# An adaLN transformer block on eight cores: a reordered first stage, and attention products issued in groups

## The diff under test

In the first stage VectorE no longer computes low parts, and GpSimd does all of them. The row of silu values stays in PSUM and is read from there. The value sums of a chunk share two banks instead of four, opened by a matmul of zeros, and are copied out in twos. Each of the eight query weights has its own buffer, and the loads are issued in another order. The last two turns of the own rows move into the query pieces. The last four pairs of modulation blocks move from attention into the query pieces 1 to 3, and the first maxima begin at piece 28 instead of 20. In attention the value products of tiles k and k + 1 are issued together, and the denominators of four tiles (two pairs) in one stretch.

```diff
-OWN_TURNS = (0, 0, 0, 1, 1, 1, 2, 3)
+OWN_TURNS = (0, 0, 0, 0, 0, 1, 2, 3)
+OWN_LAST = [KB - 2, KB - 1]
...
-def low_engine(ch, k):
-    return "dve" if ch and k % 2 == 0 else "pool"
...
-LATE_AT = {(ch, k): n for ch in (1, 2, 3) for k, n in zip(range(3, KB), (1, 2, 2, 2, 1))}
+LATE_AT = {(ch, k): n for ch in (1, 2, 3) for k, n in zip(range(1, KB - 1), (1, 1, 2, 2, 1, 1))}
+LATE_OWN = {1: 2, 2: 3, 3: 3}
+OWN_BANKS = (2, 3, 0, 1, 0, 1, 2, 3)
...
+DEN_STEP = (23, 33, 39, 47)
...
-EARLY_FIRST = 20
+EARLY_FIRST = 28
+TURN_PIECE = 56
...
-LATE_STEP = [NS + 5, NS + 15, NS + 25, NS + 35, 2 * NS + 8, 2 * NS + 18, 3 * NS + 8, 3 * NS + 18]
-GATE_STEP = LATE_STEP[-1] + 5
+GATE_STEP = 10
...
                 def load_wq(m):
                     if m < 2:
                         sp.wait_ge(mod_done, LEAD)
-                    elif m < WQ_BUFS:
+                    elif m < KVB + 2:
                         sp.wait_ge(tp_done, TURN_NO[NKV - 1, KB - 1] + 1)
                     else:
-                        sp.wait_ge(acc_done, KV_UNITS + m - WQ_BUFS + 1)
+                        sp.wait_ge(acc_done, KV_UNITS)
...
+                load_rope(OWN)
+                load_wq(4)
+                load_pair(LEAD + LATE_EARLY)
+                load_pair(LEAD + LATE_EARLY + 1)
                 for m in range(KVB):
+                    store(NKV - 1, m)
+                load_pair(LEAD + LATE_EARLY + 2)
+                load_wq(5)
+                load_pair(LEAD + LATE_EARLY + 3)
...
                 load_k(0)
+                store(OWN, 0)
+                load_q(0)
+                load_wq(6)
+                store(OWN, 1)
+                load_wq(7)
+                store(OWN, 2)
+                sp.wait_ge(mod_done, NPAIR)
+                load_q(1)
+                load_k(1)
...
+                    if k == 0 and a % 2 == 0:
+                        nc.tensor.matmul(acc[:, KVB + a // 2, :], zeros_b[:, 0:P], zeros_b[:, :], start=True, stop=False)
...
                 for piece, (m, k) in enumerate(Q_PIECES):
                     if m and k == 1:
                         rotate(OWN, m - 1)
+                        for _ in range(LATE_OWN.get(m, 0)):
+                            mod_late()
+                        if m == max(LATE_OWN):
+                            finish_mod()
...
                     if piece == EARLY_FIRST:
-                        pe.wait_ge(v_free, NT)
+                        pe.wait_ge(mod_done, NPAIR)
                         pe.wait_ge(h_hi, len(TURNS))
...
                     for k in range(NT):
-                        at_step = n - LAST_STEP[k] - PV_LAG
+                        at_step = n - LAST_STEP[k | 1] - PV_LAG
                         if at_step >= 0 and at_step % NS == 0 and at_step // NS < HKV:
                             products(at_step // NS, k)
                     for j in range(PAIRS):
-                        at_step = n - LAST_STEP[2 * j + 1] - DEN_LAG
+                        at_step = n - DEN_STEP[j // 2]
                         if at_step >= 0 and at_step % NS == 0 and at_step // NS < HKV:
                             denominators(at_step // NS, j)
```

More of the change, by code:

```diff
@@ L42 @@
 LATE_EARLY = 12
+MOD_LATE = LATE - LATE_EARLY
 NPAIR = LEAD + LATE
@@ L104, in rot_no @@
     return ch * KVB + m
-LATE_AT = {(ch, k): n for ch in (1, 2, 3) for k, n in zip(range(3, KB), (1, 2, 2, 2, 1))}
+LATE_AT = {(ch, k): n for ch in (1, 2, 3) for k, n in zip(range(1, KB - 1), (1, 1, 2, 2, 1, 1))}
+LATE_OWN = {1: 2, 2: 3, 3: 3}
+assert sum(LATE_AT.values()) == 2 * LATE_EARLY and sum(LATE_OWN.values()) == 2 * MOD_LATE
+OWN_BANKS = (2, 3, 0, 1, 0, 1, 2, 3)
 UNITS_PER_STEP = CH // P
@@ L163, with early_piece @@
 Q_PIECES = [(m, k) for m in range(QB) for k in range(KB)]
-EARLY_FIRST = 20
+EARLY_FIRST = 28
+TURN_PIECE = 56
+def early_piece(i):
+    turn = next(j for j, r in enumerate(EARLY) if RING[r][3] is None)
+    if i < turn:
+        return EARLY_FIRST + i * (TURN_PIECE - EARLY_FIRST) // turn
+    return TURN_PIECE + (i - turn) * (len(Q_PIECES) - TURN_PIECE) // (len(EARLY) - turn)
 def early_at(piece):
-    n = len(Q_PIECES) - EARLY_FIRST
-    j = piece - EARLY_FIRST
-    return EARLY[len(EARLY) * j // n:len(EARLY) * (j + 1) // n] if j >= 0 else []
+    return [r for i, r in enumerate(EARLY) if early_piece(i) == piece]
 RING_AT = {s: [r for r, use in enumerate(RING) if use[0] == s] for s in range(ALL_STEPS)}
@@ L286, in program @@
         wv_full = at(112 + 8, "wv_full", [P, KB, KV])
[L287 to L290, removed]
+        wq = [at(a, f"wq{i}", [P, 2, KB, P], F32R) for i, a in enumerate(WQ_AT)]
+        wq_full = [at(a + 4, f"wq_full{i}", [P, KB, P]) for i, a in enumerate(WQ_AT)]
+        pair = [at(a, f"pair{i}", [P, 2, C]) for i, a in enumerate((48, 72, 128, 136, 80, 88, 16, 24))]
         diag = at(16, "diag", [P, KB, P])
@@ L372, in program @@
         kv_in = [sem(f"kv_in{p}") for p in range(len(KV_PARTS))]
-        wq_in = [sem(f"wq_in{b}") for b in range(WQ_BUFS)]
+        wq_in = [sem(f"wq_in{b}") for b in range(QB)]
         whi_done = sem("whi_done")
@@ L595, in _ @@
                 load_pair(7)
-                load_rope(0)
-                sp.dma_start(mask_f[:, :], io["mask"]).then_inc(mask_in, 16)
                 load_pair(LEAD)
                 load_pair(LEAD + 1)
+                load_rope(0)
                 load_x(2, range(TT))
+                sp.dma_start(mask_f[:, :], io["mask"]).then_inc(mask_in, 16)
                 load_wq(0)
                 load_wq(1)
-                for m in range(KVB):
-                    store(0, m)
-                load_rope(1)
@@ L606, in _ @@
[L606 to L618, removed]
+                for ch in range(1, NKV):
+                    for m in range(KVB):
+                        store(ch - 1, m)
+                    load_rope(ch)
+                    load_pair(LEAD + 4 * ch - 2)
+                    load_pair(LEAD + 4 * ch - 1)
+                    if ch < NKV - 1:
+                        load_pair(LEAD + 4 * ch)
+                        load_x(ch + 2, range(TT))
+                        load_pair(LEAD + 4 * ch + 1)
+                    else:
+                        load_wq(2)
+                        load_wq(3)
@@ L638, in _ @@
+                load_q(0)
[6 more added lines that the diff above has]
+                load_k(1)
+                for m in range(3, QB - 2):
+                    store(OWN, m)
                 for g in range(HKV):
                     shift_rows(g)
-                    if g in (2, 3):
-                        load_pair(LEAD + LATE_EARLY + g)
-                    if g == GATE_GROUP:
+                    if g == 0:
+                        for m in range(QB - 2, QB):
+                            store(OWN, m)
+                        load_q(2)
+                        load_k(2)
+                        sp.wait_ge(scores_ready, GATE_STEP)
@@ L753, in _ @@
                     lows(turns_at(ch, k))
-                    if k == (5 if ch == 0 else 2):
+                    if k == (3 if ch == 0 else 2):
                         root(ch + 1)
[L756 to L763, removed]
+                    if ch == 1 and k in (5, 6):
+                        weight_low(KV_SPLITS + k - 5)
+                lows((OWN, k) for k in OWN_LAST)
+                weight_low(KV_SPLITS + 2)
+                low_rot(rot_no(NKV - 1, 0))
+                low_rot(rot_no(NKV - 1, 1))
+                weight_low(KV_SPLITS + 3)
+                pool.wait_ge(mod_done, LEAD + LATE_EARLY)
+                pool.wait_ge(wlo_done, KV_SPLITS + 4)
+                nc.gpsimd.memset(f32(kst[0][3 * D:3 * D + 2, :]), 1.0).then_inc(ones_done, 1)
+                pool.wait_ge(ones_done, 1)
+                for m in range(QB - 1):
+                    low_rot(rot_no(OWN, m))
+                    if m + 4 < QB:
+                        weight_low(KV_SPLITS + m + 4)
+                    if m == 4:
                         pool.wait_ge(acc_done, KV_UNITS)
-                        pool.wait_ge(mod_done, LEAD + LATE_EARLY)
-                        pool.wait_ge(wlo_done, KV_SPLITS + WQ_BUFS)
-                        for i in range(NST):
+                        pool.wait_ge(mod_done, NPAIR)
+                        pool.wait_ge(wlo_done, KV_SPLITS + QB)
+                        pool.wait_ge(q_lo, rot_no(OWN, m) + 1)
+                        for i in range(1, NST):
                             nc.gpsimd.memset(f32(kst[i][3 * D:3 * D + 2, :]), 1.0).then_inc(ones_done, 1)
                             pool.wait_ge(ones_done, i + 1)
[L770 to L773, removed]
                 low_rot(rot_no(OWN, QB - 1))
@@ L835, in modulate, with norm @@
                     nc.scalar.activation(h_full[ch % 2][:, k, :], tp[:, s % 2, :], ACT.Identity, bias=a, scale=b).then_inc(h_hi, 1)
-                def norm(ch):
+                def norm(ch, tiles):
                     act.wait_ge(offset_done, ch + 1)
-                    for a in range(TT):
+                    for a in tiles:
```

(68 more changed lines are left out.)

136 lines of the change are left out of this document (58 added, 78 removed).

## What the kernel has to compute

```python
mod = (silu(c) @ wmod).reshape(2, 6, 1, -1)          # batch 2, width 1024
sa, ca, ga, sb, cb, gb = ...                          # shift, scale and gate, twice
h = layernorm(x) * (1 + ca) + sa                      # x: 2 x 2048 x 1024, float32
Q, K = rope(h @ Wq), rope(h @ Wk)                     # 32 query heads, 8 key heads, 32 wide
V = h @ Wv
attn = softmax(where(causal, Q K^T / sqrt(32), -inf)) @ V
x = x + ga * (attn @ Wo)
h = layernorm(x) * (1 + cb) + sb
x = x + gb * (h @ W.T + b + top1_of_4_lora(h))        # ranks 8, 16, 32, 64
```

## Baseline

| | |
|---|---|
| median of 3 runs | 775.13 us (772.96 to 776.24) |
| profiled execution | 782.5 us, span 780.7 us on the slowest core |
| TensorE matmul busy | 618.1 us (79%) |
| VectorE busy | 470.9 us (60%) |
| ScalarE busy | 303.9 us (39%) |
| GpSimd busy | 295.1 us (38%) |
| chain that ended last | TensorE 49%, DMA 18%, VectorE 15%, GpSimd 6%, ScalarE 5% |

### One profiled run, no edit

How to read it: one execution, slowest core, us unless ns; L and a number is a source line. 1 busy time by engine, 2 the same in 40 slices (tenths; PEclk the granted TensorE clock), 3 DMA queues, 4 the chain that set the end, 5 groups by cost and what they waited for, 6 DMA issues and landing times.

```text
span 780.7 us, 9870 instructions; the slowest of 8 cores (756.6 to 780.7 us)
## 1 busy us (share of the span) xinstructions
PE 618.1 (79%) x3788; PEld 402.3 (52%) x3788; DVE 470.9 (60%) x928; ACT 303.9 (39%) x549; POOL 295.1 (38%) x167
## 2 busy tenths in 40 slices
PE   1765949579729655399898987679999989998997
PEld 1654838468617433245343443234544445776876
DVE  5892686655626635167778679337777563356533
ACT  1425554536400010155454453235655543335220
POOL 1751353123531132064554445216565735361000
PEclk9986998978978977599797898859999999998999
DMA  8995357561464544403032050040300041550001
GB/s 245 329 303 190 81 160 245 190 214 66 153 147 109 129 97 81 135 1 83 1 85 52 2 136 1 2 81 1 83 2 2 32 137 64 199 183 11 27 28 55
DMA packets 57746, 80.84 MB, mean 104 GB/s; under 512 B 41249, under 2 KB 41505, under 8 KB 53090
## 3 DMA queue, kind: packets, MB, share of 16 engines
q1 hardware_dynamic: 57698, 80.20, 35.5%
HBM read 69.56 MB, written 10.49 MB: 103 GB/s over the span
## 4 chain that ended last, share of the span: by engine, by line
PE 49%; DMA 18%; DVE 15%; POOL 6%; ACT 5%; SPq 3%; issue 3%; DVEq 0%; POOLq 0%
PE ps L1452 11%; PE ps L1466 9%; PE ps L1429 8%; PE ps L1601 7%; DMA pair<-in_wmodT 7%; DVE pair L1020 6%; PE ps L1477 4%; DMA wq_full<-in_wq 3%; DMA qst<-shift_row 3%; PE ps L1386 2%; ACT x L841 2%; PE ps L1398 2%; PE ps L1501 2%; DMA stage_g<-in_wT 2%; DMA q_scratch<-qhl 2%
## 5 line engine op out<-in xcount | busy, mean ns | idle before, releaser
L945 ACT ACTIVATE probs<-ps 128x512 f32<-128x512 f32 (+1 forms) x320 | 160.6, 533 | 190.9 <-PE ps L1455 98.9
L798 POOL TENSOR_TENSOR probs<-probs,probs 128x1920 f32<-128x1920 f32 (+3 forms) x64 | 153.9, 2411 | 159.5 <-ACT probs L945 139.4
L1147 DVE TENSOR_REDUCE maxp<-ps 128x1 f32<-128x512 f32 x192 | 127.7, 683 | 91.3 <-PE ps L1429 90.4
L1452 PE MATMUL ps<-qst,kst 98*128 98x512 f32 (+1 forms) x320 | 138.1, 441 | 30.5 <-DMA qst<-shift_row 29.6
L1429 PE MATMUL ps<-kst,qst 96*128 96x512 f32 (+2 forms) x320 | 131.9, 430 | 37.8 <-DVE maxp L1147 16.1
L1452 PEld LDWEIGHTS ps<-qst,kst 98*128 98x128 f32 x320 | 64.8, 204 | 107.3 <-issue 47.1
L1429 PEld LDWEIGHTS ps<-kst,qst 96*128 96x128 f32 x320 | 67.7, 214 | 48.2 <-DVE maxp L1147 18.2
L1466 PE MATMUL ps<-probs,v 128*32 128x512 f32 (+15 forms) x1024 | 91.6, 432 | 0.3 <-ACT probs L945 0.2
L1020 DVE SCALAR_TENSOR_TENSOR pair<-pair,silu_row 128x1024 f32<-128x1024 f32 x48 | 83.0, 1752 | 12.4 <-DMA pair<-in_wmodT 12.3
L1150 DVE CUSTOM_DVE_ANT_0 ps<-ps,mask_f 128x128 f32<-128x128 f32 (+3 forms) x128 | 62.4, 495 | 42.8 <-PE ps L1429 42.2
L1386 PE MATMUL ps<-hT,wk 128*128 128x512 f32 x192 | 59.8, 448 | 26.3 <-DVE xcos L1076 17.2
(11 more groups left out here) (120 smaller groups left out, 695.1 us busy)
## 6 DMA issues: line engine op xcount, KB each, us to landing
pair<-in_wmodT SPq DMA_DIRECT2D x24, 1024.0 KB, 10.6
x<-in_x SPq DMA_DIRECT2D x16, 512.0 KB, 13.1
kst<-k_scratch SPq DMA_DIRECT2D x24, 256.0 KB, 6.9
qst<-q_scratch SPq DMA_DIRECT2D x24, 256.0 KB, 4.9
wq_full<-in_wq SPq DMA_DIRECT2D x8, 512.0 KB, 7.7
k_scratch<-qhl SPq DMA_DIRECT2D x8, 512.0 KB, 3.9
q_scratch<-qhl SPq DMA_DIRECT2D x32, 128.0 KB, 2.8
stage_g<-in_wo SPq DMA_DIRECT2D x8, 512.0 KB, 3.4
```

The costliest lines, as they stand in the source:

```text
L798: nc.gpsimd.tensor_tensor(both, both, probs[second % PB][:, 2 * j + 1:NT, :, :], ALU.add).then_inc(pair_added, 1)
L945: nc.scalar.activation(probs[tile % PB][:, u0:u1, :, :].rearrange("p u h r -> p (u h r)"), s_exp[exp_buf(n)][:, 0:(u1 - u0) * P], ACT.Exp, ...
L1147: nc.vector.tensor_reduce(found, rows_in, AX.X, ALU.max).then_inc(max_taken, 1)
L1452: ins = nc.tensor.matmul(s_exp[exp_buf(n)][:, 0:(u1 - u0) * P], kst[i][0:3 * D + 2, k * P:(k + 1) * P], qst[i][0:3 * D + 2, u0:u1, :], sta ...
```

## On the chip

The edit saved 15.6% of the run time.

The changed kernel takes 659.94 us (median; 650.73 to 670.01 us in four runs), against 775.68 us before on the same chip: a ratio of 0.844 with a 95% interval of 0.833 to 0.855. Some executions run slower whatever the kernel, with a lower granted clock on one half of the cores, and the ratio leaves these out, so it is not the quotient of the two medians. The profiled execution took 657.17 us, with a span of 655.4 us on the slowest core.

What follows compares the result with a forecast made beforehand. Queries were taken as bound by a chain, attention by TensorE, and keys and values as partly held by rotations behind loads. Savings of 42 + 10 + 22 = 74 us took 775 to about 701; predicted 702, 8 in 10 between 676 and 735.

Steps and rivals of the forecast that it cites:

- Keys and values, forecast -10: Stage at 75 to 200 us: spreading modulation blocks out gives back a good part in three chunks, 10 us less.
- a chain of rotations behind a load of 7.22 us: Keys and values: rotations at a chunk's end stood behind a 7.22 us modulation load; spreading the blocks saves 10 us.
- Attention, forecast -22: Attention, bounded by TensorE: 10 us from modulation blocks moved out and 12 us from grouped products and denominators.
- the modulation blocks 10 us: Attention: a pair held VectorE and the ring of maxima for 4.26 us; removal saves 10 us, including regained clock.
- the grouping 12: Attention: products and denominators issued in twos make about 9 stretches a group instead of 19, counted as 12 us.
- 19 us for eighty: Attention: eighty fewer stretches, leaving at about 0.12 us and entering at a like price, 19 us before limits.
- Queries, forecast -42: Own rows' queries, 200 to 322 us: eight buffers and earlier loads cut 122 us to 80, despite added modulation work.
- a chain of weight loads, splits and stores: Queries: later weight loads await a free buffer and the previous store; one load is 7.71 us on the chain.
- 25 us of waits: Queries: waits of about 25 us remain beside some 55 us of TensorE at fuller clock, giving 80 us.
- The other side: Modulation loads of 4 MB crowd out weight and key loads, grouping delays exponentials; 785 us; chance of slower 0.02.
- Groups held up by 3 us each: Attention, part of the slower case: grouped products hold up the exponentials by 3 us in each group.

## Looking back

### Why the forecast was too cautious: each stage against its term

The forecast was 702 us, 676 to 735 with a chance of 8 in 10; measured were 659.9 us, a ratio of 0.844 (0.833 to 0.855). The direction was right. The largest miss is the stage of keys and values, with 43 of its 53 us not foreseen; attention was off by 14 us, and the query stage came out near its term, though in part by a wait that the forecast did not name.

**The main cause.** In keys and values and in attention TensorE waited for VectorE, ScalarE and GpSimd, not only for loads, and ran at its lower clock beside the waits; the change shortens these engines' queues or takes work out of them. The dearest single part of the slow first stage is VectorE's modulation multiply, held up by GpSimd. Keys and values went from 174.7 to 122.0 us (medians of eight cores). Put back one at a time in the changed kernel, they cost: the silu row in SBUF 15.7 us, every second low part on VectorE 11.4 us, the old order of modulation blocks 1.6 us (where runs that leave the stage alone differ by about 3 us); these three together cost 30.3 us, and with the next rows normalised in one run of four tiles, and their root later, 43.5 us (165.5 us). The 9.2 us that remain to 174.7 were not taken apart. In attention, 336.5 to 300.2 us, the eight modulation blocks that left it are worth 22.4 us with products grouped and 33.7 us without (335.0 against 301.3). The query stage, 120.7 to 82.0 us, lost two waits of TensorE, 17.3 us for a shift row and 13.9 us for weights (means of eight cores), whose loads the change issues earlier; this is read from the traces, and no run undoes it.

**Keys and values, forecast -10, measured -52.7: the step that failed.** The forecast took a chain of rotations behind a load of 7.22 us for all that could be won, and put nothing down for the other waits of TensorE (busy for 93.5 of 125 us) and for its clock. On core 3, TensorE was busy for 125.17 us at a clock of 0.84 before and 111.76 us at 0.97 after: about the same work (105 and 108 us at full clock), so 13 us of the busy time was the lower clock beside the waits, and 42 us of idle time went. Of the waits, the forecast priced the rotations (15.4 us before, 1.4 after on that core), and not the rows of the next chunk that ScalarE normalised late (18.3 to 2.2), nor the low parts on GpSimd (7.3 to 3.1). The rotations' wait did go, but not by the order of the modulation blocks, on which the forecast rested its 10 us: with the old order put back alone the wait stayed at 1.9 us on that core and the stage lost 1.6 us. With the low parts and the silu row put back as well it was 7.2 us.

**Why the silu row matters.** The modulation multiply read two operands of SBUF, and one that began while GpSimd's addition ran did not end before it. Rows of the timeline of the kernel before, in group 2 of attention, show it whole:

```profile
413.89 4.28 POOL L798 TENSOR_TENSOR probs<-probs,probs 128x1920 f32<-128x1920 f32 x1 [5.69 <-ACT probs L945]
...
415.01 4.25 DVE L1020 SCALAR_TENSOR_TENSOR pair<-pair,silu_row 128x1024 f32<-128x1024 f32 x1
419.19 0.08 DVE L1020 DVE_READ_ACCUMULATOR pair<-pair,silu_row 128x1 f32 x1
...
419.92 0.79 PE L1429 MATMUL ps<-kst,qst 96*128 96x512 f32 x1 [2.88 <-DVE maxp L1147]
```

GpSimd's addition ran to 418.17 us, as far as its spans can be trusted; the multiply, begun at 415.01, ended 1.09 us behind it, at 419.26, which is about the 1.22 us that it takes alone. TensorE waited 2.88 us for the maximum queued behind it, and its next matmul of 512 columns is recorded with 0.79 us, where the undisturbed ones have 0.40: the clock had fallen to its lower level (granted clock 0.50 from 419 to 435 us). Over the eight cores, 151 multiplies began while such an instruction of GpSimd ran, and 146 of them ended 1.0 to 1.15 us behind it; the 86 beside which GpSimd started only afterwards took 1.21 to 1.23 us. With the row in PSUM, all 48 multiplies of a core take 1.20 to 1.22 us, also beside GpSimd. The Trainium skill says the same: its page "SBUF — State Buffer", section "Who interferes with whom", states that an instruction of VectorE with two SBUF inputs contends with one of GpSimd that reads SBUF, and that one with at most one SBUF input (outside the 2-port modes) does not. The trace agrees, 4.25 us against 1.22.

**Attention, forecast -22, measured -36.3: both terms mis-sized, in opposite directions.** For attention the forecast gave the modulation blocks 10 us and the grouping 12. It read the 4.26 us that VectorE was held as the price of a pair of blocks, from a row that ends in x2; but the two are one multiply and the read of its sum, as the rows above show. So one block took 4.25 us where 1.22 would do, and the forecast missed the stall. The blocks are worth 22.4 us or more, and clock is a part of it: without grouping TensorE sat idle in attention for 22.3 us with the blocks and 5.7 without, and its clock was 0.93 against 0.98 (medians of eight cores). The grouping, in the kernel as it now is, is worth 1.1 us (300.2 us with it, 301.3 without), within the noise. The price of a stretch was read about rightly: over attention, busy time times clock (the busy time that full clock would need) fell by 14.5 us with 79 stretches fewer (289 to 275), where the forecast had 19 us for eighty. But it came back elsewhere: without grouping TensorE was busy for 140.00 of 140 us at a clock of 1.00 on core 3, with it for 134.74 at 0.96, the rest being waits, for VectorE's maxima above all (9.5 us of attention in place of 2.4) and for ScalarE's exponentials (3.7 in place of 0.9). The forecast had cut the term from 19 to 12 us for this limit; it takes nearly all of it. On such stretches the Trainium skill, page "TensorEngine Tiling (Array Packing)", section "Key Properties", says that changing the tiling mode drains TensorE; the 0.34 us from 128 columns to the next shape, against 0.88 for 512 columns to the same shape, fits that, and the run without grouping shows that the total need not follow.

**Queries, forecast -42, measured -38.7: near in size, in part by luck.** The forecast read a chain of weight loads, splits and stores as what bounds the stage, with TensorE busy for 67.2 of 122 us, and 25 us of waits were to be left; 23 us of idle time are (median of eight cores). Now no load of a weight holds TensorE. But weights had held it for only 13.9 us. The longest wait that went, 17.3 us for the shift row behind the last stores, is not in the forecast. The longest wait that is left, 19.7 us on the slowest core, is for the first query rows to be stored and read back. With the eight modulation blocks put back into attention the stage took 74.0 us, 7.4 less than the same kernel with them here. What the eight buffers and the order of loads gave each was not run by itself.

**The other side** that the forecast named, loads of 4 MB crowding out others, came in part. The query stage moved about as much in 84 us as before in 122 (169 GB/s against 117), and no weight load held TensorE; but with these loads ahead of it the store of the first query rows took 13.28 us to issue where it had taken 2.80 (slowest cores, before and after):

```profile
222.93 2.80 SPq L560 DMA_DIRECT2D q_scratch<-qhl  x4
```

```profile
173.86 13.28 SPq L563 DMA_DIRECT2D q_scratch<-qhl  x4
```

With the eight blocks and their loads put back into attention it took 3.2 to 5.5 us on the eight cores, and TensorE waited 9.7 us for the first query rows in place of 17.6 (means, both with the silu row in SBUF). That is about the 7.4 us that the move cost this stage. Groups held up by 3 us each did not come: groups 1 to 4 took 35.4 to 37.0 us. The first key product comes 4.0 us later than before; why was not tried.

### What to carry to other kernels

Look in the trace for one instruction whose longest duration is several times its shortest, and for what ran beside it: here a multiply of 1.2 us took up to 4.2 us next to GpSimd, and moving its resident operand to PSUM, which took two of the eight banks, gave more than any other single part in the slow stage (15.7 us). Look at what a merged row counts, too: the x2 of 4.26 us was one multiply, not two. Before taking busy TensorE time for work, multiply it by the granted clock; of 125.2 us busy at 0.84, 13 went with the waits. List a stage's waits by size before naming its chain: here 17 us stood behind stores that a load did not need. And price a saving on an engine by what that engine waits for next: halving the switches saved TensorE time that came back as waits for the maxima.

### What the runs showed of the hardware that was not expected

A VectorE multiply with both inputs in SBUF does not merely slow down beside GpSimd: where GpSimd was first, it ends about one normal duration after GpSimd's instruction does (418.17 and 419.26 us; 146 of 151 cases), and where GpSimd came second it is untouched (1.21 to 1.23 us in 86). With one input in PSUM it is untouched either way (1.196 to 1.223 us in 48). The changed kernel still pays this in its rotations: over the eight cores, the product of two SBUF tiles took 0.67 to 0.69 us with GpSimd idle and up to 2.83 us beside it, and the one with an input in PSUM 0.66 to 0.69 us throughout. The costs of undoing parts of the first stage added up (28.7 us singly, 30.3 together), although they lie in the same queue. And the grouping, worth 12.0 us beside the late multiplies, was worth 1.1 without them.
